# Two 0/1 mask tiles made on GpSimd instead of VectorE in a fused graph-attention and int8 feed-forward layer

**Profile.** How to read it: one execution, slowest core, us unless ns; L and a number is a source line. 1 busy time by engine, 2 the same in 40 slices (tenths; PEclk the granted TensorE clock), 3 DMA queues, 4 the chain that set the end, 5 groups by cost and what they waited for, 6 DMA issues and landing times.

```text
span 464.4 us, 9583 instructions
## 1 busy us (share of the span) xinstructions
PE 447.4 (96%) x3058; PEld 271.8 (59%) x3058; DVE 418.7 (90%) x1024; ACT 355.4 (77%) x876; POOL 240.1 (52%) x409
## 2 busy tenths in 40 slices
PE   9999999999999999999999999999999999998846
PEld 7555565555656565565656565565656565565523
DVE  2898898999999999999999999999999999888975
ACT  4676959697887969697887969697887969667752
POOL 0548358563637474563637473563637474542445
PEclk9999999999999999999999999999999999999997
DMA  8916366686896869686786969797886969443163
GB/s 276 286 36 199 85 137 126 129 191 131 184 180 143 182 169 203 141 178 125 177 185 142 176 175 196 124 199 131 186 176 144 179 168 138 80 68 44 37 103 136
DMA packets 140724, 70.44 MB, mean 152 GB/s; under 512 B 107001, under 2 KB 140674, under 8 KB 140674
## 3 DMA queue, kind: packets, MB, share of 16 engines
q1 hardware_dynamic: 133264, 58.82, 56.0%
q0 software_dynamic: 7392, 11.01, 15.6%
q10 hardware_dynamic: 18, 0.00, 0.0%
HBM read 19.88 MB, written 23.59 MB: 94 GB/s over the span
## 4 chain that ended last, share of the span: by engine, by line
PE 72%; DVE 10%; issue 7%; ACT 5%; POOL 3%; POOLq 0%; DVEq 0%; ACTq 0%
PE ps L591 71%; ACT ex L923 2%; DVE st L1169 2%; DVE y_lo L1294 1%; DVE q_lo L1318 1%; DVE xl L1187 1%; POOL rs L1711 1%; POOL u L1743 1%; DVE yw_lo L1247 1%; ACT ps L947 1%; ACT w_in L987 1%; ACT x L947 0%; DVE f L1398 0%; DVE x L1307 0%; ACT y_hi L918 0%
## 5 line engine op out<-in xcount | busy, mean ns | idle before, releaser
L591 PE MATMUL ps<-yw_hi,xt_hi 128*128 128x385 f16 (+1 forms) x384 | 125.2, 326 | 0.5 <-ACT b3w L861 0.5
L591 PE MATMUL ps<-yw_hi,xt_lo 128*128 128x385 f16 (+1 forms) x384 | 125.0, 325 | 0.0
L591 PE MATMUL ps<-yw_lo,xt_hi 128*128 128x385 f16 (+1 forms) x384 | 124.9, 325 | 0.0
L923 ACT ACTIVATE ex<-masked,ebias,k_att 128x128 f32<-128x128 f32 x192 | 92.0, 482 | 7.8 <-DVE ebias L1350 4.0
L1294 DVE TENSOR_TENSOR y_lo<-ps,y_hi 128x385 f16<-128x385 f32 (+1 forms) x128 | 67.1, 545 | 5.7 <-ACT y_hi L918 3.6
L918 ACT ACTIVATE y_hi<-ps 128x385 f16<-128x385 f32 (+1 forms) x128 | 57.8, 479 | 10.1 <-PE ps L591 10.0
L1846 POOL TENSOR_TENSOR x_t<-x_t,b 128x384 f32<-128x384 f32 x64 | 61.9, 1002 | 0.0
L1743 POOL TENSOR_TENSOR u<-ex 128x128 f32<-128x128 f32 x64 | 27.0, 447 | 67.1 <-ACT ex L923 67.1
L965 ACT ACTIVATE q_hi<-ps,c_s 128x512 f16<-128x512 f32 x48 | 32.9, 686 | 34.8 <-PE ps L591 34.8
L591 PE MATMUL ps<-xt_lo,a_hi 128*128 128x512 f16 x144 | 54.6, 379 | 0.0
L591 PE MATMUL ps<-xt_hi,a_lo 128*128 128x512 f16 x144 | 54.6, 379 | 0.0
(11 more groups left out here) (160 smaller groups left out, 1035.4 us busy)
## 6 DMA issues: line engine op xcount, KB each, us to landing
x_t<-x SPq DMA_DIRECT2D x16, 768.0 KB, 6.6
out<-brow SPq DMA_DIRECT2D x14, 768.0 KB, 4.5
out<-w_in POOLq DMA_DIRECT2D x14, 768.0 KB, 7.2
adj_t<-adj SPq DMA_DIRECT2D x16, 256.0 KB, 3.2
w_in<-L_gnn_W SPq DMA_DIRECT2D x6, 192.0 KB, 4.1
w_in<-L_gnn_W SPq DMA_DIRECT2D x2, 576.0 KB, 8.0
out<-w_in SPq DMA_DIRECT2D x1, 768.0 KB, 3.6
out<-w_in SPq DMA_DIRECT2D x4, 192.0 KB, 2.9
```

The lines of the kernel that those rows point to most:

```text
L591: mm = pe.matmul(acc, st, mv, start=(opens and n == 0), stop=(closes and n == len(pairs) - 1))
L923: ins = nc.scalar.activation(ex[:, kind, i], masked[:, kind, i], ACT.Exp, bias=ebias[:, kind, i:i + 1], scale=k_att[:], accum_out=esum[:, ...
```

**Timings so far.**

- median of 3 runs: 468.43 us (467.05 to 469.16)
- profiled execution: 466.38 us, span 464.4 us
- TensorE busy: 447.4 us, 96%
- VectorE busy: 418.7 us, 90%
- ScalarE busy: 355.4 us, 77%
- GpSimd busy: 240.1 us, 52%
- granted TensorE clock, mean: 0.993

**Computes.**

```python
def gnn(x, adj, adj, W1, b1, W2, b2, W3, b3, W4, b4):      # x is layernormed
    q, k = x @ W1.T + b1, x @ W2.T + b2
    att = einsum('bnd,bmd->bnm', q, k) / 28.0
    dia_att = softmax(where(adj == 0, NEG, att))
    prior_att = softmax(where(adj == 0, NEG, 2.0 * adj + 4.0 * adj))
    fusion_att = softmax(where(adj == 0, NEG, dia_att * prior_att))     # F
    g_x1 = (fusion_att @ x) @ W3.T + b3
    no_self_att = softmax(where(adj == 1, NEG, att))                    # P
    g_x2 = (no_self_att @ g_x1) @ W4.T + b4
    return g_x1 + g_x2

x = x + gnn(layernorm(x), adj, adj, ...)
x = x + (int8(layernorm(x) / 0.02) @ weight_t) * EFF_SCALE + bias
```

**Change tried.** The function `keeps` moves from the VectorE program to the GpSimd program. Each `!=` on VectorE, one operation, becomes one GpSimd instruction with two operations, `(adj == c) == 0`. It stands between `p_norm` and `f_norm` in every step but the first, where it follows `constants`. GpSimd additionally waits there for the `f2` of the step before, the last reader of the `keep0` half that is overwritten.

```diff
-            def keeps(t, half):
-
-                dve.wait_ge(adj_loaded[half], slot_count(t, half, 0))
-                dve.wait_ge(bound_done, t + 0)
-                nc.vector.tensor_scalar(keep0[:, half], adj_t[:, half], 0.0, None, ALU.not_equal)
-                nc.vector.tensor_scalar(keep1[:], adj_t[:, half], 1.0, None, ALU.not_equal
-                                        ).then_inc(keep_done, 1)
-
...
             def first_step(t, half):
                 y_low(t, half, FIRST[1])
-                keeps(t, half)
...
                 y_low(t, half, 2)
                 y_low(t, half, 3)
-                keeps(t, half)
                 fusion(t, prev)
...
+            def keeps(t, half):
+
+                pool.wait_ge(ident_ready, 1)
+                pool.wait_ge(adj_loaded[half], slot_count(t, half, 0))
+                pool.wait_ge(bound_done, t + 0)
+                if not is_first(t):
+                    pool.wait_ge(f2_done, t - 1)
+                nc.gpsimd.tensor_scalar(keep0[:, half], adj_t[:, half], 0.0, 0.0, ALU.is_equal, ALU.is_equal)
+                nc.gpsimd.tensor_scalar(keep1[:], adj_t[:, half], 1.0, 0.0, ALU.is_equal, ALU.is_equal
+                                        ).then_inc(keep_done, 1)
+
...
                     constants()
+                    keeps(t, half)
                     x_low_half(t, 1)
...
                 if b:
                     p_norm(t)
+                    keeps(t, half)
                     f_norm(t)
```

**Estimate beforehand.** TensorE was taken to bound the middle, VectorE following closely. Losses of 4.5 us or nothing in the middle, with about 1 us at start and end, were weighted to about 3 us: 471.5 us, range 467.6 to 480.

**After the run.** Change in run time: +2.4%.

The kernel with the change takes 479.31 us (median of 4 runs, 478.37 to 481.88), beside 468.8 us (467.05 to 469.73) for the kernel before. The ratio is 1.0237, with a 95% interval of 1.0184 to 1.0291: about 11 us slower. The profiled execution took 480.24 us. Executions of the kernel before took from 466.4 to 470.1 us, the shorter ones at a mean granted clock of 0.992 to 0.993 and the longer ones at 0.987 to 0.989, and the profiled one (466.38 us, 0.993) is among the shorter, so the two traces lie 14.0 us apart and the medians 10.5.

The account below looks back on a forecast made before the run.

Parts of the forecast that it names:

- What bounds the kernel: Middle of the kernel: TensorE is busy all 26.0 us of each 26 us stretch, so time taken from VectorE brings nothing.
- The slack: Middle step: gt_lo ends at 223.75 and the products needing it start at 224.21, so 0.46 us of delay is absorbed.
- The cost of one GpSimd comparison: Between pn and fn on GpSimd: each of the two new operations estimated at 0.9 us for 512 columns.
- VectorE held up between its four products: Middle steps: products f alternate with GpSimd's operations and end 1.2 us later, leaving 0.35 us a step, 4.5 over 13.
- Its other branch: Middle steps: VectorE runs its four products at once, nothing is left of the loss; within 0.5%, at 469.0 us.
- The middle steps: 1.2 us later, less 0.41 of VectorE idle time and 0.46 of slack: 0.35 us lost a step, 4.5 over 13.
- Start and end: First and last steps: about 1 us lost in both cases, because the bounds of the last step wait for GpSimd.
- The dearest case: Whole kernel, VectorE's products alternating with GpSimd: 4.5 us over 13 steps, with about 1 us at start and end.

**Why the time came out in the range although the mechanism was another one.**

**Main cause.** The changed kernel is slower because the 0/1 masks come too late for ScalarE. The two GpSimd comparisons take 3.9 us (on VectorE they took 1.1), and they begin only when P is normalised. ScalarE executes in order and stands before `bound`, which reads the masks, for 14.4 us in all over 16 steps. Behind `bound` wait high parts of P, F and q that TensorE needs. Three runs show it, beside 468.0 to 469.0 us for the kernel before. With the same two instructions added on GpSimd, but the masks still made by VectorE, the kernel took 470.1 us instead of 479.3. With the masks made on GpSimd by instructions of together 2.2 instead of 3.9 us, it took 471.5. With the same slow instructions placed ahead of the product of the exponentials, so that the masks are ready in time in all steps but the first, it took 473.4. About 2 us of the 10.5 have another cause: they were also lost with the masks made by VectorE, at the start, where the prior terms that ScalarE needs come behind the new work on GpSimd.

**What bounds the kernel: right.** The prediction said that TensorE fills the middle and that nothing taken from VectorE can bring time there. VectorE's work fell by 18.9 us, and no step became shorter.

**The slack: right but for 0.1 us.** The prediction read 0.46 us between the end of gt_lo, VectorE's low part of the product of P and F, and TensorE's products that need it. In a middle step of the changed kernel gt_lo came 0.48 us later, and those products started 0.12 us later, 0.10 us behind its end: so 0.36 us of the slack could be used.

**The cost of one GpSimd comparison: mis-sized, by more than two.** The prediction took 0.9 us for 512 columns, from two instructions that multiply and add over 384 (0.68 us each). Measured are 1.95 and 1.92 us. Of eight forms tried over 512 elements, mult and add together took 0.61 us (float32) and 0.80 us (int32; 0.63 in another run), and every form with a comparison 1.67 us or more at the median (a single one 1.55 in that other run). The model instruction was the one fast form. The Trainium skill, "GPSIMD Engine Reference", section "Elementwise — side-by-side cycle accounting", gives 769 ns as measured for 512 elements in its best case. The mult and add forms, with 0.61 to 0.80 us, come near it or below; the comparisons here, with 1.55 to 2.1, are far from it. The same page, "Engine selection", calls GpSimd roughly line-rate for one input; with 1.95 us on GpSimd against 0.41 for an undisturbed comparison on VectorE, the traces disagree for comparisons.

**VectorE held up between its four products: wrong.** The prediction let the comparisons on GpSimd and the products `f` on VectorE alternate, and took 4.5 us over 13 steps from that. The median product took 0.342 us, beside 0.340 before. In the middle step that was followed, all four began and ended while the first comparison ran. Its other branch, 469.0 us if VectorE is not held, had its condition met and was 10 us short, because it too left out ScalarE's wait. The row that the prediction generalised was a meeting with `pn`, the normalisation of P, a GpSimd instruction with two inputs. The Trainium skill, "SBUF — State Buffer", section "Who interferes with whom", says that a VectorE instruction with two SBUF inputs contends with a GpSimd instruction that reads SBUF, and that the loser blocks fully. The long `f` beside `pn` (1.18 us) agrees; the four short ones beside a comparison don't, and the measurement decides. A product that started 0.1 us behind a GpSimd comparison did take 0.68 us, which is a delay but far from the comparison's 1.98 us. With the faster GpSimd instructions two products in most steps took 0.50 and 0.69 us, and the middle steps lost nothing. VectorE's own comparisons were slowed beside GpSimd's (0.83 instead of 0.41 us) where both engines made them, and that cost nothing in the middle steps either.

**The middle steps: over-sized, and for another reason.** 0.116 us a step were lost, 1.3 us over eleven steps, instead of 0.35 a step. The path is the late mask, then the late `p_hl` on ScalarE, then the idle VectorE.

**Start and end, "about 1 us": the term that failed most.** In the profiled execution the first steps lost 4.6 us and the last step 4.6 us. Of the first, 2.1 us were also lost where GpSimd had the same work and nobody waited for it; the rest, 2.5 us, came only with the late masks. The prediction did say that the bounds of the last step wait for GpSimd, and there it had the right wait. But it took half the duration, and it did not follow the wait further: in the last step two of the three q_hi stand behind `bound`, so TensorE stood idle 4.40 us instead of 1.47. It also did not look at the second step, where ScalarE waited 2.72 us for the masks. With only the last step's comparisons back on VectorE the kernel took 474.2 us, with only those of the first three steps back 475.6 us.

**The clock: not foreseen.** Behind the 4.40 us of idle time TensorE was granted its lower level: 0.72 on average over 6 us of the last step, 0.60 over 6 us of the tail. That is about 1.65 us of the last step. The 2.9 us that the trace loses after it stand beside the lower clock too, but they are not shown to be the masks' doing: with the comparisons earlier in the step, and no loss in the last step, the same stretch took 37.2 us, beside 37.3 with the change and 34.4 before. The profiled execution of the kernel before took 466.4 us, beside a median of 468.8; that is 2.4 of the 3.5 us by which the two traces differ more than the medians. Why the clock falls in the tail of some executions stays open.

So the forecast of a slower kernel held, but its way there did not. The dearest case that its terms add up to is 5.5 us, about 474 us; the 480 at the top of its range rests on none of its terms. That 479.3 us lies inside is luck. The mis-sized instruction carries much of the gap: with a pair of 2.2 us, near the 1.8 assumed, the kernel took 471.5 us, the very number forecast. But in its trace the middle steps lost nothing; the loss lay in the start and the last step.

**What to carry to other kernels.**

When work moves to another engine, ask first who reads its result and what stands behind that reader in its own queue. In the middle steps GpSimd had room for the work, and ScalarE's order decided what it cost. Steps at the edges of a pipeline have less overlap than the middle, so count the wait there separately: 16 equal moves cost 0.1 us each in the middle, and over 4 us each at the start and in the last step. Take the price of an instruction only from a row with the same operation, and see that the engine is idle in every step where you place it, not only in the one you looked at.

**What the runs showed of the hardware.**

- A GpSimd instruction with one input over 128x512 elements takes 0.61 us (float32) or 0.63 to 0.80 us (int32) as mult and add, 1.58 us as a single mult (int32), 1.55 to 1.7 us as a single comparison and 1.9 to 2.4 us with a comparison and a second operation, all as medians of a run. A single operation costs more than mult and add together.
- Four VectorE products with two SBUF inputs ran at 0.34 to 0.37 us while a GpSimd comparison was under way; one that started 0.1 us behind the comparison took 0.68 us, and beside the two-input `pn` of the last step the first took 0.9 and 1.18 us (after and before the change).
- TensorE's wait of 4.40 us in the last step of the changed kernel was followed by slower products (granted clock 0.72 over 6 us). Waits of 1 to 2 us in the second step were followed by 0.50 over 6 us in one execution of another run, and by 1.00 in that of the changed kernel.
- In the tail the clock fell in some executions (0.53 over 6 us) and not in others (1.00 in the kernel before), though the last step ahead of it took no longer (24.6 us with the comparisons earlier in the step, 24.9 before).
